# A two-layer decoder: softmax reciprocals and expert gates spread by transfers through DRAM instead of by TensorE

### What does this kernel compute?

```python
# first cross attention
scores = einsum('bhqd,bhkd->bhqk', q, k) * atten_scale + bias * head_scale
attn = softmax(scores)
out = einsum('bhqk,bhkd->bqhd', attn, v).reshape(...) @ W_out + b_out
# layer 0 experts
probs = softmax(x @ gate_w)                  # B, T, E
top_p, top_idx = top_k(transpose(probs), 14) # per batch row and expert
h = gelu(x[top_idx] @ w1); y = (h @ w2) * top_p, added at top_idx
# layer 1 experts
gate = softmax(x @ Wg + bg); thr = sigmoid(x @ Wt + bt) * 0.125
w = relu(gate - thr); w = w / sum(w)
h = gelu(x @ W1[e] + b1[e])
out = sum_e w[e] * (h @ W2[e] + b2[e])
```

### What was edited?

In the first cross attention the reciprocals are written to DRAM by a transfer that ScalarE issues at step 4 of the phase, and read back to all partitions at step 7; the TensorE and ScalarE work for them goes, and there is one buffer for each group. In the expert layers the gates are stored by expert, turned during the first expert's hidden product, written to DRAM and read back to all partitions one expert ahead. The mask products, the block of gates and its halves go. The output bias is added after the third expert's output and is one product of 8 rows. The hardware loops are unrolled. Two masks and fifteen loads of a bias go.

```diff
-CONST_LOADS = 6
-SA_LOADS, XA_LOADS, FFN_LOADS = 8, 13, 6 + B
+CONST_LOADS = 4
+SA_LOADS, XA_LOADS, FFN_LOADS = 8, 13, 7
...
-        inv_rows = [inv_area[:, i * 128:(i + 1) * 128] for i in range(2)]
-        inv_cols = inv_area[:, 1024:1536]
+        inv_cols = [inv_area[:, 0:512], inv_area[:, 512:512 + 384]]
...
+        gates_kept = [nc.dram_tensor(f"gates_kept{l}", (E * B, S), fp32).ap() for l in range(2)]
+        inv_kept = [nc.dram_tensor(f"inv_kept{g}", (128, SIZES[g]), fp32).ap() for g in range(2)]
...
-            def turn_sums(b, g):
...
-            def spread_sums(b, g):
...
-                        if k == 4:
-                            turn_sums(mine, g)
-                        if k == 6:
-                            spread_sums(mine, g)
...
-            def copy_turned(b, g):
...
-            def copy_spread(b, g):
...
+            def keep_sums(b, g):
+
+                act.wait_ge(m["inv"], 2 * b + g + 1)
+                if b:
+                    act.wait_ge(ld_inv[g], 16 * b)
+                act.dma_start(inv_kept[g], row_inv[:, GA * g:GA * g + SIZES[g]]).then_inc(inv_out[g], 16)
+
+            def spread_sums(b, g):
+                act.wait_ge(inv_out[g], 16 * (b + 1))
+                if b:
+                    act.wait_ge(m["norm"], 2 * b + g - 1)
+                act.dma_start(inv_cols[g], inv_kept[g].rearrange("(a p) t -> a (p t)", a=1)
+                              .broadcast_to([128, width(g)])).then_inc(ld_inv[g], 16)
...
-                    if mine >= 0 and k == 5:
-                        copy_turned(mine, g)
+                    if mine >= 0 and k == 4:
+                        keep_sums(mine, g)
                     if mine >= 0 and k == 7:
-                        copy_spread(mine, g)
+                        spread_sums(mine, g)
...
-                    dve.wait_ge(m["turn"], 2 * b + g - 1)
+                    dve.wait_ge(inv_out[g], 16 * b)
...
-                dve.wait_ge(m["invc"], 2 * b + g + 1)
+                dve.wait_ge(ld_inv[g], 16 * (b + 1))
...
-                inv = inv_cols[:, 0:width(g)].rearrange("p (t c) -> p t c", c=128)
+                inv = inv_cols[g].rearrange("p (c t) -> p t c", c=128)
...
-            def gates_product(e, par):
...
-            def step(e, par, final=False):
-
-                gates_product(e, par)
-                for f in range(NF):
-                    if not final:
-                        hidden_product(e + 1, 1 - par, f)
-                    output_product(e, par, f)
+            def turn_gates():
+                pe.wait_ge(m["gates"], 1)
+                nc.tensor.transpose(PS[:, 7, 0:S], routed, ident[0:S, 0:S]).then_inc(m["gtr"], 1)
+
+            def output_bias():
+                pe.wait_ge(m["picked"], 1)
+                pe.wait_ge(m["rows"], 16)
+                for a in range(2):
+                    mm = nc.tensor.matmul(PS[:, 6 + a, 0:HALF], b2[:, :], w_rows[:, a * HALF:(a + 1) * HALF],
+                                          start=True, stop=True)
+                mm.then_inc(m["b2mm"], 1)
             pe.wait_ge(m["xsp"], 1)
             for f in range(NF):
                 hidden_product(0, 0, f)
-            pe.wait_ge(m["gates"], 1)
-            nc.tensor.transpose(PS[:, 7, 0:S], routed[:, :, :].rearrange("p b e -> p (b e)"),
-                                ident[0:S, 0:S]).then_inc(m["gtr"], 1)
-            pe.wait_ge(m["blk"], 1)
-            if l == 1:
-                for a in range(2):
-                    mm = nc.tensor.matmul(PS[:, 4 + a, 0:HALF], b2[:, :],
-                                          w_blk[:, a * HB:(a + 1) * HB, :], start=True, stop=True)
-                mm.then_inc(m["b2mm"], 1)
-
-            pe.wait_ge(m["bsp"], 1)
-            step(0, 0)
-            step(1, 1)
-            with pe.Fori(2, E - 3, 2) as i:
-                step(i, 0)
-                step(i + 1, 1)
-            step(E - 2, 0)
-            step(E - 1, 1, final=True)
+                if f == (1 if l == 0 else 3):
+                    turn_gates()
+            for e in range(E):
+                if l == 1 and e == 2:
+                    output_bias()
+                for f in range(NF):
+                    if e + 1 < E:
+                        hidden_product(e + 1, (e + 1) % 2, f)
+                    output_product(e, e % 2, f)
...
-            def copy_gates(e, par):
...
-            def step(e, par, final=False):
-                if not final:
-                    gelu(e + 1, 0)
-                high(e, NF - 1)
-                copy_gates(e, par)
-                if not final:
-                    for f in range(1, NF):
-                        gelu(e + 1, f)
-                        high(e + 1, f - 1)
+            def keep_gates():
+
+                act.wait_ge(m["picked"], 1)
+                act.dma_start(gates_kept[l], w_be).then_inc(m["kept"], 16)
+
+            def spread_gates(e):
+                if e == 0:
+                    act.wait_ge(m["kept"], 16)
+                if e >= 2:
+                    act.wait_ge(m["ymul"], e - 1)
+                act.dma_start(w_cols[:, e % 2, :].rearrange("p (b s) -> p b s", b=B),
+                              gates_kept[l][e * B:(e + 1) * B, :].rearrange("(a b) s -> a b s", a=1)
+                              .broadcast_to([128, B, S])).then_inc(ld_gates[l][e % 2], 16)
+
+            def bias_rows():
+                act.dma_start(w_rows.rearrange("e (b s) -> e b s", b=B),
+                              gates_kept[l].rearrange("(e b) s -> e b s", e=E)).then_inc(m["rows"], 16)
             gelu(0, 0)
             for f in range(1, NF):
                 gelu(0, f)
                 high(0, f - 1)
-            step(0, 0)
-            step(1, 1)
-            with act.Fori(2, E - 3, 2) as i:
-                step(i, 0)
-                step(i + 1, 1)
-            step(E - 2, 0)
-            step(E - 1, 1, final=True)
+            keep_gates()
+            for e in range(E):
+                if e + 1 < E:
+                    gelu(e + 1, 0)
+                high(e, NF - 1)
+                if e == 0:
+                    spread_gates(0)
+                    spread_gates(1)
+                    if l == 1:
+                        bias_rows()
+                if 0 < e < E - 1:
+                    spread_gates(e + 1)
+                if e + 1 < E:
+                    for f in range(1, NF):
+                        gelu(e + 1, f)
+                        high(e + 1, f - 1)
...
-                nc.vector.tensor_tensor(routed[:, :, :], G, per_batch(st[2]), ALU.mult).then_inc(m["gates"], 1)
+                nc.vector.tensor_tensor(by_expert, G, per_batch(st[2]), ALU.mult).then_inc(m["gates"], 1)
...
-                chain.link(dve, nc.vector.tensor_tensor(w_be[:, :], gT[:, :], work[:, 0:S], ALU.mult))
+                nc.vector.tensor_tensor(w_be[:, :], gT[:, :], work[:, 0:S], ALU.mult).then_inc(m["picked"], 1)
             else:
-                chain.link(dve, nc.vector.tensor_copy(w_be[:, :], PS[:, 7, 0:S]))
-            ins = nc.vector.tensor_tensor(
-                w_blk[:, :, :], w_be[:, :].rearrange("p (a s) -> p a s", a=1).broadcast_to([128, B, S]),
-                batch_mask[:, :].rearrange("p (b a) -> p b a", a=1).broadcast_to([128, B, S]), ALU.mult)
-            ins.then_inc(m["blk"], 1)
-            dve.wait_ge(m["blk"], 1)
-
-            flat = w_blk[:, :, :].rearrange("p b s -> p (b s)")
...
-            def select(e, par):
-
-                wait_past(dve, m["wmm"], e, 2)
-                nc.vector.tensor_copy(mask_cols[par], expert_mask[:, bass.ds(e, 1)].broadcast_to([128, 128]))\
-                    .then_inc(m["wsel"], 1)
-
+                nc.vector.tensor_copy(w_be[:, :], PS[:, 7, 0:S]).then_inc(m["picked"], 1)
             def low(e, f):
                 dve.wait_ge(m["hhi"], NF * e + f + 1)
                 at = slice(f * NTOK, (f + 1) * NTOK)
                 nc.vector.tensor_tensor(hid_hl[1][:, at], hidden[:, f, :], hid_hl[0][:, at].bitcast(fp32),
                                         ALU.subtract).then_inc(m["hlo"], 1)
-            if l == 1:
-                dve.wait_ge(m["b2mm"], 1)
-                nc.vector.tensor_tensor(halves(X[:, :]), halves(X[:, :]), two(4), ALU.add).then_inc(m["ymul"], 1)
-            select(0, 0)
-            start = chain.count
-
-            def step(e, par, final=False):
+            def step(e):
                 low(e, NF - 1)
-                if not final:
-                    select(e + 1, 1 - par)
+                if e + 1 < E:
                     for f in range(NF - 2):
                         low(e + 1, f)
                 dve.wait_ge(m["y"], NF * e + NF)
-                dve.wait_ge(m["wcols"], e + 1)
-                ins = nc.vector.tensor_tensor(halves(XC[:, :]), two(4), halves(w_cols[:, par, :]), ALU.mult)
-                ins.then_inc(m["ymul"], 1)
-                if not final:
+                dve.wait_ge(ld_gates[l][e % 2], 16 * (e // 2 + 1))
```

(101 more changed lines are left out.)

### Where does the old version spend its time?

One profiled execution on the slowest core, in us unless ns is written; L12 is line 12 of the kernel. 1 busy time (PEld: TensorE's weight loads), 2 busy tenths in 40 slices (PEclk: granted clock), 3 DMA queues, 4 the chain that ended last, 5 costly groups with the idle time before them and its releaser, 6 DMA issues.

```text
span 1578.4 us, 26530 instructions
## 1 busy us (share of the span) xinstructions
PE 1479.7 (94%) x9578; PEld 1099.4 (70%) x9578; DVE 1089.2 (69%) x2111; ACT 929.1 (59%) x1959; POOL 802.4 (51%) x440
## 2 busy tenths in 40 slices
PE   7889999999999999999979988699999999996898
PEld 4548888888888888888749845355555655553597
DVE  5547777777777777777447755677777777770587
ACT  3436666666676666766427734266666666653376
POOL 4145434444333334441035445078888888897363
PEclk9999999999999999999989989699999999997899
DMA  3131111111111111110201030354454545320110
GB/s 79 37 101 40 40 40 40 40 40 40 40 40 40 40 39 35 30 30 7 78 27 41 33 79 21 79 122 114 110 126 102 135 97 140 67 54 0 54 40 25
DMA packets 61067, 92.48 MB, mean 59 GB/s; under 512 B 9166, under 2 KB 47502, under 8 KB 60814
## 3 DMA queue, kind: packets, MB, share of 16 engines
q1 hardware_dynamic: 59566, 90.59, 22.4%
q10 hardware_dynamic: 1376, 0.26, 0.1%
HBM read 51.89 MB, written 1.97 MB: 34 GB/s over the span
## 4 chain that ended last, share of the span: by engine, by line
PE 85%; DVE 8%; issue 2%; ACT 2%; POOL 2%; SPq 1%; DMA 1%; ACTq 0%; POOLq 0%; DVEq 0%
PE PS L638 10%; PE PS L1034 6%; PE PS L652 5%; PE PS L626 5%; PE PS L654 5%; PE PS L653 5%; PE PS L627 5%; PE PS L628 5%; PE PS L1048 5%; PE PS L1014 5%; PE PS L1351 4%; PE PS L1352 3%; PE PS L1353 3%; PE PS L979 3%; PE PS L985 2%; PE PS L668 2%
## 5 line engine op out<-in xcount | busy, mean ns | idle before, releaser
L1137 POOL TENSOR_TENSOR QO_area<-QO_area,prob_a 125x896 f32<-125x896 f32 x160 | 335.7, 2098 | 27.9 <-ACT prob_a L1222 6.6
L818 ACT ACTIVATE HL<-PS 125x512 fp32r<-125x512 f32 (+1 forms) x384 | 207.0, 540 | 202.8 <-PE PS L638 202.1
L1286 DVE TENSOR_REDUCE QO_area<-PS 112x1 f32<-112x500 f32 x384 | 239.0, 671 | 67.3 <-PE PS L1014 67.2
L900 DVE TENSOR_TENSOR HL<-PS,HL 125x512 fp32r<-125x512 f32 (+1 forms) x384 | 238.1, 622 | 66.5 <-ACT HL L818 38.4
L1222 ACT ACTIVATE prob_a<-PS 125x448 f32<-125x448 f32 x384 | 187.5, 540 | 108.4 <-PE PS L1034 103.8
L732 POOL TENSOR_TENSOR HL<-ctx_area,ones 125x512 fp32r<-125x512 f32 (+1 forms) x64 | 93.0, 1453 | 261.6 <-PE PS L654 217.5
L626 PE MATMUL PS<-HL 128*128 128x500 f32 x336 | 152.6, 454 | 5.6 <-POOL HL L735 5.5
L652 PE MATMUL PS<-HL 125*128 125x512 f32 (+1 forms) x384 | 155.5, 405 | 1.0 <-DVE HL L900 0.9
L1034 PEld LDWEIGHTS PS<-HL 98*125 98x125 f32 x768 | 103.5, 188 | 71.3 <-ACT prob_a L1222 38.6
L1014 PE MATMUL PS<-HL 96*112 96x500 f32 x384 | 131.6, 421 | 20.3 <-DVE QO_area L1286 11.6
L828 ACT ACTIVATE prob_a<-prob_a,neg_max 128x500 f32<-128x500 f32 x192 | 135.2, 705 | 22.7 <-DVE neg_max L892 22.7
(11 more groups left out here) (213 smaller groups left out, 3150.3 us busy)
## 6 DMA issues: line engine op xcount, KB each, us to landing
HL<-prob_b SPq DMA_DIRECT2D x128, 187.5 KB, 4.0
ctx_area<-in_ctx_T SPq DMA_DIRECT2D x16, 750.0 KB, 12.3
ctx_area<-in_ctx SPq DMA_DIRECT2D x16, 750.0 KB
HL<-ctx_area SPq DMA_DIRECT2D x64, 187.5 KB, 3.8
inv_area<-in_ctx_T SPq DMA_DIRECT2D x8, 750.0 KB, 4.3
prob_a<-in_ctx_T SPq DMA_DIRECT2D x8, 750.0 KB, 4.4
ctx_area<-in_L_ffn_w SPq DMA_DIRECT2D x16, 256.0 KB, 3.0
ctx_area<-in_L_ffn_W SPq DMA_DIRECT2D x16, 256.0 KB, 2.9
```

The lines of the kernel that those rows point to most:

```text
L900: nc.vector.tensor_tensor(pL[k % 3][0:KC, 0:width(g)], PS[0:KC, 2 + k % 3, 0:width(g)], pH[k % 3][0:KC, 0:width(g)].bitcast(fp32), ALU.sub ...
L1137: nc.gpsimd.tensor_tensor(late_acc[b % 2], before, late_p[n % LATE_P], ALU.add).then_inc(m["padd"], 1)
L1286: nc.vector.tensor_reduce(late_part[b % 2][:, u // NKB, u % NKB:u % NKB + 1], PS[0:2 * S, u % NKB, 0:KB], AX, ALU.max).then_inc(m["mx"], 1)
```

### What were the times without the change?

| | us |
|---|---|
| time, median of three (lowest, highest) | 1575.04 (1573.65, 1580.17) |
| profiled execution: its own time, its span | 1580.49, 1578.4 |
| first cross attention, 134 to 770 us: TensorE, VectorE, ScalarE, GpSimd busy | 635.07, 476.77, 427.65, 242.70 |
| layer 0 experts, 830 to 911 us: the same | 78.50, 62.73, 58.96, 38.06 |
| layer 1 experts, 1492 to 1576 us: the same | 80.79, 64.71, 58.40, 38.10 |
| experts' start, 811.5 to 830 us: TensorE busy, granted clock | 11.78, 0.72 |
| experts' start, 1474 to 1492 us: the same | 13.34, 0.80 |
| load of 448 KB from DRAM (`x_kept` to `X_area`), issue to landing | 5.6 |
| load of 64 KB (a weight to `proj_w`), issue to landing | 3.3 to 5.3 |

### What happened to the run time?

Run time went down by 3.6%.

The changed kernel takes 1521.38 us (median of four, 1520.55 to 1522.98) against 1577.61 us for the kernel before: a ratio of 0.9644, 95% interval 0.9613 to 0.9675.

What follows compares the result with a forecast made beforehand. The prediction took TensorE to set the time in both places, the first cross attention and the expert layers. Its terms, 30 + 15 + 12 + 2 - 3 + 2 = 58 us saved, gave 1517 us, range 1503 to 1538.

Steps and rivals of the forecast that it cites:

- the cross attention gives 30 us of 36: First cross attention: removing TensorE's turning and spreading of reciprocals frees 36 us, 30 kept as VectorE and ScalarE come closer.
- the pause at the start of each expert layer: Expert layers, before the first gate product: TensorE stands still; the next hidden product now follows at once, 6 us a layer.
- the clock it cost: Second expert layer's start: 2 us more gained because the clock no longer falls.
- the first gate product: Start of each expert layer: the first gate product, 1.83 us of TensorE, goes.
- the output bias: Expert layers: the output bias product, hidden in the pause before, costs 1 us now.
- the other seven gate products: Each expert layer: seven gate products of 0.83 us of TensorE go; with the first, 7.6 us a layer.
- gates that land late: Expert layers: the first spread gates, two 448 KB transfers behind a write, may land late; 2 us taken off.
- fewer constant loads and no loop turns: Dropped constant loads and unrolled hardware loops together give 2 us.
- The way to a slower kernel: Cross attention: ScalarE, held by its small write 3 us beyond the buffers in 32 phases, loses 96 us: 1613 us; slower 0.02.

### Why the prediction held, and where it missed

The main cause of the 56 us is TensorE's own time in a stage where it never rests; the rest is a pause of TensorE at the start of each expert layer, with what followed from it, and the gate products. In the first cross attention TensorE had been busy 654.68 of 656.18 us, and 37.24 us of that went with the turning and spreading of the reciprocals; the stage became 34.65 us shorter. With the reciprocals still sent through DRAM and these products alone put back on a constant, the stage took 36.14 us more and the kernel 1555.82 us instead of 1521.38. With the reciprocals' part of the change alone the kernel took 1540.60 us, with the experts' part alone 1556.55, against 1576.67 of the kernel before, run beside them.

Forecast: the cross attention gives 30 us of 36, because VectorE and ScalarE come closer behind. Measured 34.65. Both did come closer, but TensorE's idle time rose by only 2.6 us, not 6, and 2.4 of them are two waits behind slow writes of the reciprocals.

Forecast: the pause at the start of each expert layer gives 6 us a layer, the clock it cost 2 us and the first gate product 1.83 us a layer, 17.7 us in all. Measured from the low half of the input to the end of the first expert's step, that stretch went from 28.6 to 19.0 us and from 27.5 to 19.7 us: 9.6 and 7.8 us, 17.4 in all. The sum held; the split did not, as the forecast put the 2 us for the clock beside the second layer. The clock gave in both: the granted clock of the stretch rose from 0.82 and 0.81 to 0.91. The forecast also had TensorE standing still all through the 5.9 us of the second layer's pause, where the output bias took 1.97 of them; that did not touch the sum, as the bias is counted by itself. With products of the gates' size put back (1524.29 us) the layers were still 11.6 and 6.3 us shorter than before, so the pause, and not those products, is the larger part of what the experts gave.

Forecast: the other seven gate products give 0.83 us each, 5.8 us a layer. This step missed; it is the term that was mis-sized. After the start the first layer gained 4.2 us (13.84 - 9.6) and the second 1.1 us (8.92 - 7.8). A gate product was not pure cost: its 0.81 us ran while VectorE finished multiplying the output of the expert before, and the output product had to wait for that in any case. Without it TensorE waits 0.24 us in each step and 1.23 us, instead of 0.41, at the last expert. So six are worth 0.57 us and one nothing, 3.4 us a layer. With spare products of that size put back a step went from 9.98 to 10.54 us, and with the output of odd experts in other PSUM banks, in a kernel that took 1521.44 us, the 0.24 us waits were gone. In the second layer the output bias also takes 1.70 us of TensorE on the path, where 1 us was forecast.

That makes 3.4 and 1.7 us, and 0.8 more and 0.6 less were measured. Most of the rest can be read from the starts of the products. TensorE has two paces for the same products, a start every 0.2067 or every 0.2027 us. Before, the first layer ran at the slower from its start to the last expert, the second at the faster. After, of the six steps that follow the first expert's, one ran at the slower pace in the first layer, about 1.0 us won, and 120 products did in the second, 0.5 us lost; there the bias products also covered one wait of 0.24 us. That gives 4.4 and 1.4 us, against 4.2 and 1.1 measured.

Forecast: 2 us lost to gates that land late, 2 us won by fewer constant loads and no loop turns. Both were nothing. The transfers of 448 KB landed 3.7 us after issue in the median and no engine is seen waiting for them; the cross attention ended at the same microsecond with and without the dropped constant loads; unrolling alone gave a ratio of 1.0010. They cancelled in the sum.

The way to a slower kernel was that ScalarE, in order behind a small write, would be held 3 us in each phase beyond what the buffers hide. The hold is real: in 16 of the 32 phases ScalarE issued the read only when the write had landed, about 2.4 us later than in the others. The buffers hid all but 2.4 us of it from TensorE in the whole stage, 1.9 of them at the last write.

### What carries over to other kernels?

Where one engine is busy all the time, count only its own instructions: 37 us of TensorE's small products were worth 35 us, and 25 us of ScalarE's copies beside them nothing. Before adding up a removed instruction that repeats, look at what the other engines do meanwhile: if the next instruction waits for them, the removed one was partly cover, here for 0.24 of 0.81 us. Small transfers issued from an engine that works in order want several steps between the write and the read that waits for it: here the read stood three steps, 4.1 us, behind a write that takes 2.4 us alone and 6.5 us behind a large load, and the engine was held in half of the phases. And before a difference of 1 us in a stage is put down to an edit, compare the spacing of the products in both traces.

### What did the runs show of the hardware?

- A write of 2 KB from 128 partitions (16 bytes each) to DRAM took 6.5 us in the median and 7.1 at most; one of 1.5 KB, in the other phase, 2.4 us. It hangs on the loads of another queue in flight, and not on the size: the one 2 KB write without a load beside it took 1.8 us, and the one 1.5 KB write with loads of 256 KB beside it 5.5 us. In the run with the reciprocals' part alone these two took 1.6 and 5.7 us.
- TensorE has two paces for the same stream of 448-column products at full granted clock: 0.2027 us or 0.2067 us from start to start, as a mean over 5 us. In the expert layers of all eight traces it changed only where a wait or the output bias had broken the stream, and held until the next such place: 355 products on end at one pace in each layer of the kernel before, 352 in the first layer with the output in other PSUM banks. In the changed kernel's first layer, with a wait in each step, it was 0.2067 from 784 to 795 us and from 835 to 845 us, else 0.2027. It is worth 1.4 us a layer. What picks the pace there isn't known. The Trainium skill, "TensorE: Matmul & The Clock Gate", section "Back-to-back issue gap", gives N / 2.4 + 2.5 ns for one isolated product at full clock, an estimate of 189 ns for 448 columns; both paces here are above it.
- VectorE took longer at the same size where it reads the reciprocals with a stride of four or three elements, as the transfer lays them. Before, then after, for a stride of four:

```profile
L922 DVE TENSOR_TENSOR QO_area<-PS,inv_area 128x384 f32<-128x384 f32 x16 | 8.8, 547 | 0.0
```

```profile
L902 DVE TENSOR_TENSOR QO_area<-PS,inv_area 128x384 f32<-128x384 f32 x16 | 13.6, 849 | 0.0
```

That is 547 to 849 ns with a stride of four; with a stride of three, in the other group, it went from 548 to 660 ns. No run changed the layout alone. VectorE was busy 495 of the 621.5 us there, and none of TensorE's waits in the stage ends with one of these.
